# Two-half weights as 256 moving columns in a routed down product, and a second gelu for part of the high halves

### What does this kernel compute?

```python
up = jnp.einsum('th,ehi->tei', xf, up_w) + up_b          # h = 128, i = 512, e = 8
hact = jax.nn.gelu(up, approximate=False)
eo = jnp.einsum('tei,eih->teh', hact, down_w) + down_b
combined = jnp.einsum('teh,te->th', eo * 0.1, w)         # w: two scores per token
```

### Which lines change?

In the down product the high and low halves of a weight block lie side by side as 256 moving columns, against the high hidden half; the low hidden half goes against the high weights alone, as before. A unit's down product is now 8 matmuls of 256 columns and 8 of 128. Columns 128 to 256 of each `pd` bank then hold the high x low part, and VectorE takes two additions to make `y`: bias plus that part, then the rest; `y_s` rises after the second. The high halves of two of the four hidden blocks are no longer copied by VectorE (the copy is half as long): ScalarE writes them in bf16 by a second gelu from the up PSUM, and raises `gh_s`. The up product that reuses that PSUM and VectorE's subtraction wait for `gh_s`.

```diff
--- before.py
+++ after.py
@@ -839,8 +839,9 @@
 
     ld, y_st = [sem(f"e_turned_rows_loaded{q}") for q in range(WAYS)], [sem(f"e_results_stored{q}") for q in range(WAYS)]
     id_ld = [sem(f"e_numbers_loaded{q}") for q in range(WAYS)]
-    up_s, gl_s, hh_s, hl_s, dn_s, y_s = (sem(n) for n in (
-        "e_up", "e_gelu", "e_hidden_high", "e_hidden_low", "e_down", "e_result"))
+    up_s, gl_s, gh_s, hh_s, hl_s, dn_s, yl_s, y_s = (sem(n) for n in (
+        "e_up", "e_gelu", "e_gelu_high", "e_hidden_high", "e_hidden_low", "e_down", "e_result_low", "e_result"))
+    DIRECT = 2
     with ExitStack() as c:
         def sb(n, s, dt=F32):
             return c.enter_context(nc.sbuf_tensor(n, s, dt))
@@ -883,9 +884,11 @@
                 dve.wait_ge(dn_s, t + 1)
                 if not (isinstance(t, int) and t < WAYS):
                     dve.wait_ge(y_st[q], 16 * U * i)
-                dve.tensor_tensor(y[:, q, :, :], pd[:, :, 0:P],
+                dve.tensor_tensor(y[:, q, :, :], pd[:, :, P:2 * P],
                                   w["down_bias"][:, bass.ds(e, 1), :].to_broadcast([P, U, P]),
-                                  ALU.add).then_inc(y_s, 1)
+                                  ALU.add).then_inc(yl_s, 1)
+                dve.wait_ge(yl_s, t + 1)
+                dve.tensor_tensor(y[:, q, :, :], pd[:, :, 0:P], y[:, q, :, :], ALU.add).then_inc(y_s, 1)
 
             def body(t, q, i, first, last):
                 u = q % 2
@@ -894,8 +897,9 @@
                 dve.wait_ge(gl_s, t + 1)
                 if not (isinstance(t, int) and t < 4):
                     dve.wait_ge(dn_s, t - 3)
-                dve.tensor_copy(hidp[:, q % 4, 0, :, :], hid[:, u, :, :]).then_inc(hh_s, 1)
+                dve.tensor_copy(hidp[:, q % 4, 0, DIRECT:, :], hid[:, u, DIRECT:, :]).then_inc(hh_s, 1)
                 dve.wait_ge(hh_s, t + 1)
+                dve.wait_ge(gh_s, t + 1)
                 dve.tensor_tensor(hidp[:, q % 4, 1, :, :], hid[:, u, :, :], hidp[:, q % 4, 0, :, :], ALU.subtract).then_inc(hl_s, 1)
 
             run_tiles(dve, N, WAYS, body)
@@ -924,10 +928,16 @@
                 act.wait_ge(up_s, t + 1)
                 if not (isinstance(t, int) and t < 2):
                     act.wait_ge(hl_s, t - 1)
+                bias = [w["up_bias"][:, bass.ds(e, 1), j:j + 1].rearrange("p e j -> p (e j)") for j in range(FB)]
                 for j in range(FB):
-                    ins = act.activation(hid[:, u, j, :], ph[:, u, j, :], ACT.Gelu,
-                                         bias=w["up_bias"][:, bass.ds(e, 1), j:j + 1].rearrange("p e j -> p (e j)"))
+                    ins = act.activation(hid[:, u, j, :], ph[:, u, j, :], ACT.Gelu, bias=bias[j])
                 ins.then_inc(gl_s, 1)
+                if not (isinstance(t, int) and t < 4):
+                    act.wait_ge(dn_s, t - 3)
+                    hold(act, w["held_act"])
+                for j in range(DIRECT):
+                    ins = act.activation(hidp[:, q % 4, 0, j, :], ph[:, u, j, :], ACT.Gelu, bias=bias[j])
+                ins.then_inc(gh_s, 1)
 
             run_tiles(act, N, WAYS, body)
 
@@ -935,6 +945,9 @@
         def _(pe):
             def part(k, e, n, size):
                 return w["experts"][:, k, bass.ds(e, 1), n:n + size].rearrange("p e n -> p (e n)")
+
+            def both_parts(e, n):
+                return w["experts"][:, :, bass.ds(e, 1), n:n + P].rearrange("p k e n -> p k (e n)")
 
             eight = [pe.alloc_register(f"unit_experts{q}") for q in range(WAYS)]
             experts, older = [None] * WAYS, [None] * WAYS
@@ -950,7 +963,7 @@
                 u, e = q % 2, experts[q]
                 pe.wait_ge(ld[q], 16 * (i + 1))
                 if not (isinstance(t, int) and t < 2):
-                    pe.wait_ge(gl_s, t - 1)
+                    pe.wait_ge(gh_s, t - 1)
                 for j in range(FB):
                     pe.matmul(ph[:, u, j, :], part(0, e, j * P, P), xT[:, q, 0, :], start=True, stop=False)
                     pe.matmul(ph[:, u, j, :], part(0, e, j * P, P), xT[:, q, 1, :], start=False, stop=False)
@@ -962,12 +975,11 @@
                 if not (isinstance(t, int) and t < 1):
                     pe.wait_ge(y_s, t)
                 for j in range(FB):
-                    hi, lo = (part(n, e, (FB + j) * P, P) for n in range(2))
-                    for n, weights in ((0, hi), (1, hi), (0, lo)):
-                        for k in range(U):
-                            toks = slice(k * P, (k + 1) * P)
-                            mm = pe.matmul(pd[:, k, 0:P], hidp[:, q % 4, n, j, toks], weights,
-                                           start=(j == 0 and n == 0 and weights is hi), stop=(j == FB - 1 and weights is lo))
+                    both = both_parts(e, (FB + j) * P)
+                    for k in range(U):
+                        toks = slice(k * P, (k + 1) * P)
+                        pe.matmul(pd[:, k, 0:2 * P].rearrange("p (n m) -> p n m", n=2), hidp[:, q % 4, 0, j, toks], both, start=(j == 0), stop=False)
+                        mm = pe.matmul(pd[:, k, 0:P], hidp[:, q % 4, 1, j, toks], part(0, e, (FB + j) * P, P), start=False, stop=(j == FB - 1))
                 mm.then_inc(dn_s, 1)
 
             def body(t, q, i, first, last):
```

More of the change, by code:

```diff
@@ L1649, in build @@
         }
-        w["held_dve"], w["held_pool"], w["held_pe"], w["held_sp"] = (
-            ctx.enter_context(nc.semaphore(n)) for n in ("held_dve", "held_pool", "held_pe", "held_sp"))
+        w["held_dve"], w["held_pool"], w["held_pe"], w["held_sp"], w["held_act"] = (
+            ctx.enter_context(nc.semaphore(n)) for n in ("held_dve", "held_pool", "held_pe", "held_sp", "held_act"))
         gates = keep("gates", [P, T, 2])
```

### What did one profiled run look like?

The page is one execution under the profiler, slowest core; times in us unless marked ns, Lnnn a source line. Parts: engine busy times, 40 slices in busy tenths (PEclk is TensorE's granted clock), DMA queues, the critical chain, the costliest instruction groups (busy, mean ns, idle before and its releaser), DMA issues. The chain is left out here.

```text
span 1199.4 us, 49809 instructions
## 1 busy us (share of the span) xinstructions
PE 1058.2 (88%) x17892; PEld 853.4 (71%) x17911; DVE 976.9 (81%) x1794; ACT 804.8 (67%) x1434; POOL 704.9 (59%) x971
## 2 busy tenths in 40 slices
PE   2499999999999999999999994476787999999768
PEld 2387878888787888888788774464565888998623
DVE  7888888988888889888888886837686888888637
ACT  4677777777777777777777755577764655555366
POOL 7555555566555555565555533777772677777700
PEclk8699999999999999999999996568899999999979
DMA  5411111111111111111111107432231453443267
GB/s 169 139 45 40 43 34 43 36 40 37 39 41 34 43 38 38 38 39 40 37 41 38 35 12 207 101 89 69 70 91 30 78 100 90 94 93 89 53 191 230
DMA packets 183064, 84.34 MB, mean 70 GB/s; under 512 B 110543, under 2 KB 175058, under 8 KB 182997
## 3 DMA queue, kind: packets, MB, share of 16 engines
q1 hardware_dynamic: 174292, 66.59, 23.0%
q0 software_dynamic: 8704, 16.87, 4.7%
HBM read 38.33 MB, written 28.26 MB: 56 GB/s over the span
## 5 line engine op out<-in xcount | busy, mean ns | idle before, releaser
L333 POOL TENSOR_TENSOR logits<-logits,inverse_sums 128x512 f32<-128x512 f32 x128 | 136.2, 1085 | 162.8 <-DVE inverse_sums L575 160.9
L636 ACT ACTIVATE mapped_values<-ring_psum 128x512 f32<-128x512 f32 x256 | 152.8, 597 | 104.2 <-PE ring_psum L738 94.6
L912 POOL DMA_INDIRECT results_dram<-e_y,e_numbers x144 | 158.3, 1100 | 71.7 <-issue 42.7
L928 ACT ACTIVATE e_hidden<-e_up_psum,up_biases 128x256 f32<-128x256 f32 x288 | 112.8, 474 | 98.6 <-PE e_up_psum L957 94.1
L738 PE MATMUL ring_psum<-value_map_parts,ctxT_parts 128*64 128x512 bf16 x1536 | 177.6, 380 | 0.0
L440 DVE TENSOR_TENSOR keys_and_queries<-ring_psum,bias_cols 128x512 f32<-128x512 f32 x256 | 164.8, 684 | 2.2 <-PE ring_psum L724 0.4
L1104 POOL DMA_INDIRECT slots_dram<-m_rows,rows_to_fill x128 | 130.9, 1023 | 52.4 <-issue 37.6
L738 PEld LDWEIGHTS ring_psum<-value_map_parts,ctxT_parts 128*64 128x64 bf16 x1536 | 89.3, 110 | 64.5 <-issue 1.2
L548 DVE TENSOR_REDUCE row_maximum<-scores_and_gates_psum 128x8 f32<-128x512 f32 x128 | 82.5, 686 | 57.6 <-PE scores_and_gates_psum L752 57.6
L791 PE MATMUL out_psum<-mapped_values,probs_turned_sb 128*64 128x128 f32 x2048 | 125.9, 276 | 0.7 <-ACT probs_turned_sb L631 0.7
L791 PEld LDWEIGHTS out_psum<-mapped_values,probs_turned_sb 128*64 128x64 f32 x2048 | 110.5, 137 | 11.7 <-issue 10.8
(11 more groups left out here) (221 smaller groups left out, 2907.1 us busy)
## 6 DMA issues: line engine op xcount, KB each, us to landing
c_results<-results_dram SPq DMA_DIRECT2D x16, 512.0 KB
gate_sides_tile<-gate_sides_dram SPq DMA_DIRECT2D x256, 18.8 KB, 1.7
x_tile<-in_x SPq DMA_DIRECT2D x64, 64.0 KB, 1.8
ctxT_tile<-in_ctxT SPq DMA_DIRECT2D x64, 64.0 KB, 1.9
key_centres<-key_table_dram SPq DMA_DIRECT2D x64, 64.0 KB
x_again<-in_x SPq DMA_DIRECT2D x64, 64.0 KB, 1.9
out<-c_out SPq DMA_DIRECT2D x16, 256.0 KB, 2.8
gate_sides_dram<-x_sb SPq DMA_DIRECT2D x10, 320.0 KB
```

The lines of the kernel that those rows point to most:

```text
L333: pool.tensor_tensor(z[:, u, heads, :], z[:, u, heads, :], inv[:, u, heads].unsqueeze(2).to_broadcast([P, HP, S]), ALU.mult).then_inc(p_s, 1)
L636: act.activation(vp[:, n // 2, n % 2 * K4:(n % 2 + 1) * K4, :], ring[n % 3][:, :, :], ACT.Copy).then_inc(ve_s, 1)
L912: pool.indirect_dma_start(results, bass.IndirectOffsetOnAxis(idn[:, q, k:k + 1], 0), y[:, q, k, :], None, bounds_check=2 * T * P - 1, oob_ ...
L928: ins = act.activation(hid[:, u, j, :], ph[:, u, j, :], ACT.Gelu, bias=w["up_bias"][:, bass.ds(e, 1), j:j + 1].rearrange("p e j -> p (e j)"))
```

### How long did it take before?

| what | before |
| --- | --- |
| median of three | 1200.66 us (1200.55 to 1201.34) |
| the profiled execution's own time | 1201.11 us, span 1199.4 us |
| TensorE, VectorE, ScalarE, GpSimd busy over the span | 88%, 81%, 67%, 59% |
| first and last matmul of the routed down product start at | 933.3 and 1134.0 us |
| granted clock from 950 to 1110 us | 1.00 of full speed |

### What happened to the run time?

The edit hardly moved the run time (+0.31%).

The changed kernel takes 1206.26 us (median of 8, 1204.54 to 1206.89) against 1202.58 us (median of 8, 1200.55 to 1204.09) for the kernel before, run beside it: a ratio of 1.0031, interval 1.0021 to 1.0041. It is slower by 3.7 us. The profiled execution takes 1205.76 us with a span of 1204.0 us, 4.65 us more than the profiled execution before; the mean granted clock is 0.942 against 0.941.

The account below looks back on a forecast made before the run. TensorE and GpSimd were taken as full in the routed block, with the down product's single PSUM buffer on the path; 4 to 9 us of waits less 2 to 3 us back gave about +3.5 us: 1204.0 us, range 1197 to 1211.

Parts of the forecast that it names:

- The wait: Routed block, single down-product PSUM buffer: the second addition of 0.42 us holds TensorE 0.05 to 0.12 us per unit, 4 to 9 us.
- GpSimd catches up: End of GpSimd's writes: a slower TensorE lets GpSimd, nearly 6 us behind the last result, give 2 to 3 us back.
- The sum, +3.5 us: Whole kernel: 4 to 9 us of TensorE waits against 2 to 3 us back from GpSimd, about +3.5 us.
- TensorE's columns: Down product: columns stay 3,072, and the wider matmuls gain TensorE 0.02 us of a unit at most.
- VectorE and ScalarE: Routed unit: VectorE stays below 2.65 us; ScalarE's two added gelus, 0.79 us, fit in its 1.35 us idle.
- The other side: Not slower: short handover, GpSimd's writes less disturbed, near 1198.5 us; chances 0.20 for faster, 0.30 for within 0.2%.

### Why was the prediction right?

The main cause is the second addition ahead of the release of the single PSUM buffer. The changed kernel is slower by 3.7 us (ratio 1.0031); with a second PSUM buffer for the down product, and all of the change kept, it took 1201.45 us against 1201.78 us for the kernel before (0.9994, interval 0.9983 to 1.0004); with one buffer but only one addition, leaving out the high x low part, it took 1200.51 us (0.9986). Either end of that wait, cut alone, removes the whole loss: GpSimd's last write ended at 1140.67 us in the kernel before, at 1145.54 in the changed one, and at 1140.03 and 1140.63 in these two. GpSimd, which is nearly as full as TensorE, follows and does not set the pace: in the changed kernel the first write of a unit starts 1.50 us behind the unit's result in one unit after another (1034.19 after 1032.69, 1036.96 after 1035.46), and does not fall further behind.

- **The wait.** The prediction let the second addition end so late that TensorE would wait 0.05 to 0.12 us in each of 72 units. In the trace the unit grew from 2.65 to 2.76 us. In one unit of the changed kernel the last up matmul starts at 1032.71, and in a stream the next one would come 0.11 us later, at 1032.82; the down product starts at 1032.94, a wait of 0.12 us, the upper end of the estimate. That the size came out is in part luck, since two of its terms were off by 0.1 us and cancelled: the handover from VectorE to TensorE takes 0.24 us (1035.46 to 1035.70), not 0.15, while the down product takes 1.50 us from a weight load that was held back, not the 1.60 us counted from a load issued early.
- **GpSimd catches up.** The prediction gave 2 to 3 us back at the end of the block, where GpSimd's writes trailed the last result by nearly 6 us. They trail by 3.60 us instead of 5.82: 2.2 us back, in one profiled execution of each kernel. With two additions and 128 columns, which is slower still, they trail by 3.34 us; in the three kernels rid of the wait (a second buffer, one addition, the second gelu alone) by 4.3 to 5.8 us. The prediction took GpSimd to be as full as TensorE from two writes at the end of the block, which take 2.58 us with their gaps. Within the block two took 2.65 us (1031.16 to 1033.81 in the kernel before), a whole unit, so that holds, though the rows at the end don't show it.
- **The sum, +3.5 us.** The medians differ by 3.7 us, the profiled executions by 4.65. Over the routed block, 72 units at 0.11 us make 8 us, yet the last result comes only 7.1 us later, of which 0.9 us are there already at the first down product (934.2 us against 933.3). The missing 2 us are won where the loop of eight units turns over. In six turns between 970 and 1094 us one result follows the other after 3.59 to 3.72 us, where it was 3.77 to 3.99 in the kernel before: 1.5 us less in all, where six waits of 0.11 us would have made it 0.7 us more. The prediction had no term for that, and its price of a wait was on the mean lower than the 0.11 us measured, so the sum is closer than its terms. The mechanism carried the forecast; the per-unit price alone would have overstated it.
- **TensorE's columns.** The prediction gave the wider matmuls 0.02 us of a unit at most. Inside the loop that holds: without the wait a unit takes 2.63 us with 256 columns (second PSUM buffer) against 2.65 us with 128. There eight matmuls fewer are little, since the columns stay 3,072. It left out the turn of the loop, which is shorter with fewer matmuls: with 128 columns put back and the two additions kept, the kernel took 1209.55 us (1.0052), and results across a turn were 4.16 us apart on the mean instead of the changed kernel's 3.62. The Trainium skill, "TensorE: Matmul & The Clock Gate", section "Step-by-step: what each phase is for", says that matmuls in a stream follow one another by their number of columns, with the drain of one hidden behind the next; the trace agrees, with 1.33 and 1.34 us for the same columns in 16 and in 24 matmuls.
- **VectorE and ScalarE.** The prediction had both fit in the unit. They do: in the unit shown VectorE idles 0.29 us for the down product, ScalarE 0.56 us for the up product after its two added gelus, which take 0.86 us (0.79 was estimated). There was less room than the prediction read: the 1.35 us that ScalarE idled in its row belong to a longer unit, and in the next one it was 1.08 us (start at 1034.46). The second gelu with the half copy alone, and the rest as before, took 1200.61 us (0.9985, interval 0.9973 to 0.9997).
- **The other side.** The way to "not slower" was a handover short enough for the second addition to end in time. With 0.24 us it was longer than estimated instead. Nor did the shorter copy on VectorE shorten GpSimd's writes: all 144 took 159.8 us, where it was 158.3.

### What carries over to other kernels?

Where an accumulator has one buffer, add up the loop around it: product, read-out, handover back. A read-out that grows by one short step costs time as soon as this loop is longer than all of TensorE's work for a unit (here 2.76 us against 2.63), even if every engine still has idle time by the busy shares. Splitting a product into two column groups saves no columns and has to be paid for by the engine that adds the groups; a second accumulator buffer hides that. Here it brought the time back to that of the kernel before (0.9994) and no further: with 256 columns the turns of the loop were shorter, but some up products then waited for their rows (2.3 us from 960 to 1100 us are put down to those loads).

### What did the runs show of the hardware?

The handover from an addition on VectorE to a held weight load on TensorE took 0.24 to 0.25 us, in the changed kernel and with 128 columns and two additions; that is more than from the modelled end of TensorE's last matmul to VectorE (0.14 us). A weight load that is free to go starts while the matmul ahead of it is still under way (a load at 1031.41 beside a matmul that started at 1031.40, in the kernel before), so the start of a load is not the start of its product: that is the 0.10 us by which the prediction had the down product too long, and why 0.13 us were expected between 128 and 256 columns where 0.01 us were measured.

Most of GpSimd's writes that start within VectorE's copy last longer. In the changed kernel's timeline:

```profile
1032.62 0.41 DVE L900 CAST e_hidden_parts<-e_hidden 128x512 bf16<-128x512 f32 x1
...
1032.73 1.15 POOL L916 DMA_INDIRECT results_dram<-e_y,e_numbers  x1 [0.30 <-issue]
...
1034.19 0.98 POOL L916 DMA_INDIRECT results_dram<-e_y,e_numbers  x1 [0.30 <-issue]
```

The write that starts within the copy takes 1.15 us, the next one, with no copy beside it, 0.98. Of the 58 writes that start within a copy, 50 take 1.12 to 1.22 us and 8 take 0.98 or 0.99. Of the other 86, 67 take 0.98 or 0.99, but 19 take 1.28 to 1.78, so the copy is not the only thing that lengthens a write. The Trainium skill, "SBUF — State Buffer", section "Who interferes with whom", says that a copy or cast on VectorE can take the port pair that it shares with GpSimd; the 50 longer writes agree, the 8 short ones show that it does not happen each time, and no run here took the copy away to test it.
